# Attention with two rotated halves: one projection of 128 features instead of a doubled one, halves of the rotation in two tiles, key masks by head

## The diff under test

Each head's 8 features of q and of k are projected once: two projections of 128 columns a chunk instead of four. The rotation now multiplies the same silu tile by the cosines into one tile and by the sines into another, so a 32-row group of either tile holds one half of the rotation of four heads. The energies of the four heads of a group become a sum of two matmuls over the halves, accumulated in PSUM, each with weights of 32 rows and 128 columns (4 heads of 32 keys). The keys are masked by head: three masks by ScalarE and one by VectorE, where there were two by ScalarE. The silu tile is used as two buffers by turns, the angles are computed for one tile and shifted by pi/2, and the loop over groups is now the inner one.

```diff
 def project(b, c):
-    for i in range(4):
+    for i in range(2):
         mm = pe.matmul(QK_BANK[:, i * P:(i + 1) * P], wqk[:, i, :], xt[c][:], start=True, stop=True)
...
 def energy(b, c):
     wait(pe, masked_ready, m + 1)
+    wait(pe, last_head_masked, m + 1)
     for j in range(KB):
-        for g in range(G):
-            rows = slice(32 * g, 32 * g + 32)
-            for a in range(2):
-                mm = pe.matmul(bank[g][64 * a:64 * a + 64, span(j)],
-                               km[c % 2][rows, a, j, :, :].rearrange("p x m -> p (x m)"),
-                               roped[c][rows, 2 * a, KW * j:P], start=True, stop=True)
+        for a in range(2):
+            for g in range(G):
+                rows = slice(32 * g, 32 * g + 32)
+                mm = pe.matmul(bank[g][:, span(j)], km[c % 2][rows, a, j, :, :].rearrange("p r m -> p (r m)"),
+                               roped[c][rows, 2 * a, KW * j:P], start=(a == 0), stop=(a == 1),
+                               skip_group_check=True)
...
 def silus(b, c):
+    half = slice(2 * (c % 2), 2 * (c % 2) + 2)
-    wait(act, roped_ready, m)
-    act.activation(silu[:].rearrange("p i s -> p (i s)"), QK_BANK, ACT.Silu).then_inc(silu_ready, 1)
+    wait(act, roped_ready, m - 1)
+    act.activation(silu[:, half, :].rearrange("p i s -> p (i s)"), QK_BANK[:, 0:2 * P],
+                   ACT.Silu).then_inc(silu_ready, 1)
...
 def mask_keys(b, c):
-    for x in range(2):
-        op = act.activation(km[c % 2][:, :, :, x, :],
+    for r in range(R - 1):
+        op = act.activation(km[c % 2][:, :, :, r, :],
                             roped[c][:, 1:4:2, :].rearrange("p a (j m) -> p a j m", m=KW), ACT.Copy,
-                            scale=const("pairmask")[:, x:x + 1])
+                            scale=const("headmask")[:, r:r + 1])
...
 def rope(b, c):
     dve.tensor_tensor(roped[c][:].rearrange("p (a i) s -> p a i s", a=2),
-                      silu[:].rearrange("p (a i) s -> p a i s", a=2),
+                      silu[:, 2 * (c % 2):2 * (c % 2) + 2, :].unsqueeze(1).broadcast_to(by_half),
                       rot[:, :, c * P:(c + 1) * P].unsqueeze(2).broadcast_to(by_half), ALU.mult
                       ).then_inc(roped_ready, 1)
+
+def mask_last_head(b, c):
+    m = CH * b + c
+    wait(dve, roped_ready, m + 1)
+    wait(dve, energy_done, m - 1)
+    dve.tensor_scalar(km[c % 2][:, :, :, R - 1, :],
+                      roped[c][:, 1:4:2, :].rearrange("p a (j m) -> p a j m", m=KW),
+                      const("headmask")[:, R - 1:R], None, ALU.mult).then_inc(last_head_masked, 1)
...
 # VectorE's chunk of stage B
     if not first:
         gate_stats(t - 1)
+    if not (last and c > 1):
+        mask_last_head(b + (c + 2) // CH, (c + 2) % CH)
     if not (last and c > 0):
         rope(b + (c + LAG) // CH, (c + LAG) % CH)
```

More of the change, by code:

```diff
@@ L37 @@
 H, HD = 16, 8
-FEAT = 2 * HD
 G, R = 4, H // 4
@@ L68 @@
 _at = 0
-for _name, _width in (("ident", P), ("causal", BLOCKS), ("before", P), ("ones", P), ("pos", S), ("pairmask", 2), ("phase", 1), ("blockdiag", 2 * P), ("slot", SLOT_TILES), ("expert", E),
+for _name, _width in (("ident", P), ("causal", BLOCKS), ("before", P), ("ones", P), ("pos", S), ("headmask", R), ("blockdiag", P), ("slot", SLOT_TILES), ("expert", E),
                       ("minus_half", 1), ("pad", PT), ("pad_row", PT * PR), ("result", NT)):
@@ L89, in constant_table @@
     put("pos", np.arange(S)[None, :])
[L90 to L95, removed]
+    put("headmask", p // HD % R == np.arange(R)[None, :])
+    put("blockdiag", p // HD == R * (n % G) + n // 32)
     put("slot", MT * np.arange(SLOT_TILES)[None, :])
@@ L122, in known, with build @@
     return isinstance(n, int) and n == value
-def build(nc, x, wv_router, g1t, g2, wq2, wk2, theta2, wo, norm_rows, experts, consts, out):
+def build(nc, x, wv_router, g1t, g2, wq, wk, theta, wo, norm_rows, experts, consts, out):
     rows_sorted = nc.dram_tensor("rows_sorted", (ROWS, ROW), F32, kind="Internal").ap()
@@ L169, in build @@
         g2_sb = sb("g2_sb", [HD, D])
-        wqk = sb("wqk", [P, 4, P])
-        theta_sb = sb("theta_sb", [P, 2])
+        wqk = sb("wqk", [P, 2, P])
+        theta_sb = sb("theta_sb", [P, 1])
         wo_sb = sb("wo_sb", [P, D])
@@ L192, in build @@
         roped = [sb(f"roped{c}", [P, 4, P]) for c in range(SLOTS_B)]
-        km = [sb(f"km{h}", [P, 2, KB, 2, KW]) for h in range(2)]
+        km = [sb(f"km{h}", [P, 2, KB, R, KW]) for h in range(2)]
         ring_w_all = sb("ring_w_all", [P, RING * WROW])
@@ L257, in build @@
             "picks_ready ranks_done ranks_read gaps_ready exp_ready scattered")
-        vmask_zeroed, qk_done, silu_ready, roped_ready, masked_ready, vg_done, vg_ready = sems(
-            "vmask_zeroed qk_done silu_ready roped_ready masked_ready vg_done vg_ready")
+        vmask_zeroed, qk_done, silu_ready, roped_ready, masked_ready, last_head_masked, vg_done, vg_ready = sems(
+            "vmask_zeroed qk_done silu_ready roped_ready masked_ready last_head_masked vg_done vg_ready")
         kt_done, ktok_ready, energy_done, energy_ready, o_done, oT_ready = sems(
@@ L309, in _ @@
             sp.dma_start(cst[:], consts).then_inc(consts_loaded, 16)
-            sp.dma_start(theta_sb[:], theta2).then_inc(theta_loaded, 16)
+            sp.dma_start(theta_sb[:], theta).then_inc(theta_loaded, 16)
             for b in range(1, 3):
@@ L317, in _ @@
                 load_x(b)
-            for dst, src in ((wcat[:, 0:D], wv_router[:, 0:D]), (wqk[:, 0:4:2, :], wq2), (wqk[:, 1:4:2, :], wk2),
+            for dst, src in ((wcat[:, 0:D], wv_router[:, 0:D]), (wqk[:, 0, :], wq), (wqk[:, 1, :], wk),
                              (wo_sb[:], wo), (norm_sb[:], norm_rows)):
@@ L909, in angles @@
             def angles(i):
+                sines, turns0 = rot[:, 1, :], turns[:, 1, :]
                 wait(dve, rot_step, i)
-                if i < 2:
-                    op = dve.tensor_scalar(rot[:, i, :], const("pos"), theta_sb[:, i:i + 1], None, ALU.mult)
+                if i == 0:
+                    op = dve.tensor_scalar(sines, const("pos"), theta_sb[:, 0:1], None, ALU.mult)
+                elif i == 1:
+                    op = dve.tensor_scalar(turns0, sines, float(1 / (2 * np.pi)), magic, ALU.mult, ALU.add)
                 elif i == 2:
[L915 to L919, removed]
+                    op = dve.tensor_scalar(turns0, turns0, magic, None, ALU.subtract)
+                elif i < 6:
+                    op = dve.scalar_tensor_tensor(out=sines, in0=turns0, scalar=-(part1, part2, part3)[i - 3], in1=sines,
                                                   op0=ALU.mult, op1=ALU.add)
+                elif i == 6:
+                    op = dve.tensor_scalar(rot[:, 0, :], sines, float(np.pi / 2), None, ALU.add)
                 elif i == 7:
-                    op = dve.tensor_scalar(rot[:], rot[:], const("phase"), None, ALU.add)
+                    op = dve.tensor_scalar(turns, rot[:], float(np.pi), -two_pi, ALU.is_gt, ALU.mult)
                 elif i == 8:
-                    op = dve.tensor_scalar(turns, rot[:], float(np.pi), -two_pi, ALU.is_gt, ALU.mult)
-                elif i == 9:
                     op = dve.tensor_tensor(rot[:], rot[:], turns, ALU.add)
@@ L1044, in keep_state @@
                 wait(dve, o_done, CH * b + c)
-                dve.tensor_tensor(state_sb[c % 2][:].rearrange("p a w -> p (a w)"), S_BANK[:, 0:2 * P],
-                                  const("blockdiag"), ALU.mult).then_inc(state_ready, 1)
+                dve.tensor_tensor(state_sb[c % 2][:], S_BANK[:, 0:2 * P].rearrange("p (a w) -> p a w", a=2),
+                                  const("blockdiag").unsqueeze(1).broadcast_to([P, 2, P]), ALU.mult).then_inc(state_ready, 1)
             for i in range(B + CHOICE_LAG + 2):
@@ L1056, in _ @@
                     op.then_inc(count_w_ready, 1)
-                if i < 11:
+                if i < 10:
                     angles(i)
@@ L1062, in _ @@
                     rope(0, (i - 14) // 2)
+                if i in (15, 17):
+                    mask_last_head(0, (i - 15) // 2)
             def attention():
@@ L1180, in _ @@
                                       ).then_inc(combine_step if k < K - 1 else combined, 1)
-_INS = ["x", "wv_router", "g1t", "g2", "wq2", "wk2", "theta2", "wo", "norm_rows", "experts", "consts"]
+_INS = ["x", "wv_router", "g1t", "g2", "wq", "wk", "theta", "wo", "norm_rows", "experts", "consts"]
 def kernel(L0_attn_x, L0_attn_Wq, L0_attn_Wk, L0_attn_Wv, L0_attn_Wo, L0_attn_G1, L0_attn_G2, L0_attn_gamma,
@@ L1192, in arr @@
         return np.asarray(a)
-    def twice(w):
-        w = arr(w).reshape(D, G, 2, 2, 1, HD).transpose(0, 2, 1, 3, 4, 5)
-        return np.ascontiguousarray(np.broadcast_to(w, (D, 2, G, 2, 2, HD)).reshape(D, 2, P))
-    theta = arr(L0_attn_theta).reshape(G, 2, 2, 1, HD).transpose(1, 0, 2, 3, 4)
-    theta = np.broadcast_to(theta, (2, G, 2, 2, HD)).reshape(2, P).T
     up = arr(L0_ffn_Wup)
```

(6 more changed lines are left out.)

## The computation

```python
def _lrpe(t, theta):                       # t: (b, h, n, 8)
    ang = theta * idx                      # idx: 0 .. n-1
    return jnp.concatenate([t * jnp.cos(ang), t * jnp.sin(ang)], axis=-1)   # 16 features a head
...
q = jax.nn.silu(x @ Wq); k = jax.nn.silu(x @ Wk); v = x @ Wv
q, k, v = (split(q), split(k), split(v))   # 16 heads of 8
q = _lrpe(q, theta); k = _lrpe(k, theta)
energy = jnp.einsum('bhnd,bhmd->bhnm', q, k) * mask      # causal, no softmax
out = jnp.einsum('bhnm,bhmd->bhnd', energy, v)
out = layernorm((out @ Wo) * sigmoid(x @ G1 @ G2)) * gamma + beta
```

## Baseline

| what | value |
|---|---|
| median of 3 runs | 839.05 us (837.87 to 839.23) |
| the profiled execution | 838.22 us, span 836.4 us |
| mean granted TensorE clock | 0.946 |
| TensorE matmul busy | 748.8 us, 90% of the span |
| TensorE weight loads busy | 691.1 us, 83% |
| VectorE busy | 468.6 us, 56% |
| ScalarE busy | 374.1 us, 45% |
| GpSimd busy | 491.1 us, 59% |
| chain that ended last | TensorE 81%, DMA 8%, VectorE 6%, GpSimd 3% |

### One profiled run, no edit

The page is one execution under the profiler, slowest core; times in us unless marked ns, Lnnn a source line. Parts: engine busy times, 40 slices in busy tenths (PEclk is TensorE's granted clock), DMA queues, the critical chain, the costliest instruction groups (busy, mean ns, idle before and its releaser), DMA issues.

```text
span 836.4 us, 30480 instructions
## 1 busy us (share of the span) xinstructions
PE 748.8 (90%) x10982; PEld 691.1 (83%) x10982; DVE 468.6 (56%) x1375; ACT 374.1 (45%) x971; POOL 491.1 (59%) x595
## 2 busy tenths in 40 slices
PE   2897999999999999959999999999999999999400
PEld 2886989889899989858999999999999999999400
DVE  5967766676666666653444444444444444443286
ACT  4774445555454555524444444444444444444100
POOL 4423877787768777608656566665666656656400
PEclk9966999999999999979999999999999999999855
DMA  6622433333333333345777777877787777775399
GB/s 194 191 101 64 139 97 94 96 79 95 95 90 82 93 97 90 86 147 204 243 234 234 236 246 235 246 235 237 225 263 241 246 234 248 238 244 180 103 379 349
DMA packets 151425, 151.20 MB, mean 181 GB/s; under 512 B 50640, under 2 KB 128352, under 8 KB 151392
## 3 DMA queue, kind: packets, MB, share of 16 engines
q1 hardware_dynamic: 137760, 121.69, 48.8%
q0 software_dynamic: 13632, 29.09, 9.8%
HBM read 109.07 MB, written 41.65 MB: 180 GB/s over the span
## 4 chain that ended last, share of the span: by engine, by line
PE 81%; DMA 8%; DVE 6%; POOL 3%; issue 1%; ACT 1%; SPq 1%; POOLq 0%; DVEq 0%; ACTq 0%
PE bank L696 21%; PE bank L685 10%; PE e_banks L685 10%; PE e_banks L573 8%; PE bank L558 7%; PE bank L644 5%; DMA big<-y_rows 4%; PE bank L563 4%; PE bank L651 3%; PE bank L639 3%; PE e_banks L675 3%; PE bank L627 2%; PE bank L581 2%; DMA route_buf<-rows_sorted 2%; PE e_banks L549 1%; POOL out_rstd L431 1%
## 5 line engine op out<-in xcount | busy, mean ns | idle before, releaser
L511 POOL DMA_INDIRECT y_rows<-route_buf x216 | 211.1, 977 | 67.8 <-issue 65.2
L498 POOL DMA_INDIRECT rows_sorted<-big,pos_slot x192 | 187.5, 976 | 61.3 <-issue 60.5
L696 PEld LDWEIGHTS bank<-ring_w_all,energy_sb 128*128 128x128 f32 x1728 | 209.8, 192 | 5.5
L696 PE MATMUL bank<-ring_w_all,energy_sb 128*128 128x128 f32 x1728 | 210.2, 275 | 0.0
L1145 DVE TENSOR_TENSOR route_buf<-bank,ring_w_all 128x256 f32<-128x256 f32 x108 | 45.8, 424 | 220.0 <-PE bank L696 220.0
L842 ACT ACTIVATE energy_sb<-e_banks,ring_w_all 128x256 f32<-128x256 f32 x216 | 90.6, 471 | 118.3 <-PE e_banks L685 117.2
L842 ACT ACTIVATE energy_sb<-bank,ring_w_all 128x256 f32<-128x256 f32 x216 | 90.5, 471 | 111.6 <-PE bank L685 110.5
L1018 DVE TENSOR_TENSOR energy_sb<-e_banks,cst 128x640 f32<-128x640 f32 x128 | 99.5, 819 | 53.1 <-PE e_banks L573 50.0
L685 PE MATMUL e_banks<-silu,ring_w_all 128*128 128x256 f32 x432 | 103.5, 383 | 0.0
L685 PE MATMUL bank<-silu,ring_w_all 128*128 128x256 f32 x432 | 102.3, 380 | 0.0
L685 PEld LDWEIGHTS e_banks<-silu,ring_w_all 128*128 128x128 f32 x432 | 78.8, 192 | 8.7
(11 more groups left out here) (119 smaller groups left out, 885.9 us busy)
## 6 DMA issues: line engine op xcount, KB each, us to landing
ring_w_all<-experts SPq DMA_DIRECT2D x108, 578.0 KB, 3.8
route_buf<-rows_sorted SPq DMA_DIRECT2D x108, 130.0 KB, 3.1
big<-y_rows SPq DMA_DIRECT2D x16, 768.0 KB, 8.3
ring_w_all<-x SPq DMA_DIRECT2D x16, 256.0 KB, 2.8
kept_T<-ring_w_all SPq DMA_DIRECT2D x16, 256.0 KB, 2.1
xt<-kept_T SPq DMA_DIRECT2D x64, 64.0 KB
kept_v<-v_sb SPq DMA_DIRECT2D x64, 64.0 KB
vmask<-kept_v SPq DMA_DIRECT2D x256, 16.0 KB
```

The costliest lines, as they stand in the source:

```text
L498: pool.indirect_dma_start(rows_sorted, bass.IndirectOffsetOnAxis(pos_slot[:, k, t:t + 1], 0), big_rows[:, t, :], None).then_inc(scattered, 16)
L511: pool.indirect_dma_start(y_rows, bass.IndirectOffsetOnAxis(ring_x[j][:, c, D:D + 1].bitcast(U32), 0), ring_y[j][:, c, :], None).then_inc( ...
L696: mm = pe.matmul(bank[6 + j % 2][:, c * D:(c + 1) * D], hid[j % 2][:, f, c * P:(c + 1) * P], ring_w[j][:, W_DOWN + f * D:W_DOWN + (f + 1) ...
```

## A guess before measuring

TensorE was taken to bound stage B: 0.85 us lost in energies against 0.55 us gained from projections, net +0.3 us a chunk times some 62 chunks, +18 us, so 857 us, range 825 to 884.

## Measured

Change in run time: +2.8%.

The kernel after takes 863.88 us (median of 4 runs, 859.21 to 865.85) against 838.7 us: a ratio of 1.0281, 95% interval 1.0255 to 1.0307. The change makes it slower by about 25 us.

A forecast was written before the change was run, and what follows sets the result against it.

The forecast's parts named there:

- The loss in the energies: Stage B energies: wider weight loads take likeliest 1.8 us instead of about 0.95, costing about 0.85 us a chunk.
- that bracket: Stage B energies: 96 to 136 ns a full-width pair, 16 pairs a row group, giving 1.5 to 2.2 us.
- The upper end: Projections in stage B: a pair with 128 weight columns was taken to cost 136 ns.
- The lower end: Router pair streaming 12 columns: 139 ns at a clock near 0.69, scaled to some 96 ns at full clock.
- The gain from the projections: Stage B projections: removing 4 of 8 instructions in 1.09 us saves TensorE 0.55 us a chunk.
- The sum: Stage B: energies' loss less projections' gain, net +0.3 us a chunk over some 62 chunks, +18 us.
- The masks: Stage B: VectorE's extra mask, 0.35 us a chunk, and ScalarE's third, 0.5 us, stay off the path.
- The other side: Stage B: loads hide behind streams, energies stay near 1.0 us, scatters then hold stage C; 823 us, faster at 0.27.

## Looking back

### Why the prediction was right, and where its sizes were off

**The outcome.** The forecast was slower, 857 us in a range of 825 to 884; 863.9 us was measured, slower by 25 us. It argued that stage B (64 chunks of attention) is bound by TensorE, that two projections less give back about half a microsecond a chunk, and that weights of 128 columns instead of 64 make the energies lose more than that. The way and its cause came out so; that TensorE alone bounds the kernel before did not, and both terms of the sum were off.

**The main cause** is the width of the weight loads in the energies. With 32 rows and 128 columns a load lasts 187 ns where one with 64 columns lasted 131 ns, and each row group of the array (32 rows) gets through its 16 load and matmul pairs of a chunk at 112 ns a pair however short the streams are (128 columns down to 32): 1.92 us a chunk against 0.95 us. With only the columns of the weights cut to 64 in the kernel after, the pairs sped up to 58 ns as the streams shortened, the energies fell to 1.36 us and the kernel took 839.3 us instead of 863.9. The other 0.4 us of the energies came back only when the two halves of the rotation also wrote to different column halves of the array (0.98 us, 834.6 us), so eight tiles side by side instead of four are the smaller part of the cause. Accumulation in PSUM was no part of it (with weights of 64 columns, 1.36 us with it and without it), nor the new order of the loops, without which the kernel took 877.2 us.

The Trainium skill, "TensorE: Matmul & The Clock Gate", section "LDWEIGHTS (loading the stationary operand)", says that a load's time goes with its columns and not with its rows, so that a 32x128 load takes as long as a 128x128 one. The trace agrees: 187 ns for 32x128 in the energies and 192 ns for 128x128 in the projections. By the same section's figure (columns divided by 1.2, in ns) 128 and 64 columns would be an estimated 107 and 53 ns; a row group's pairs took 112 and 58 ns when loads bounded them, and the measured values are the ones to use.

**The loss in the energies** was put at 0.85 us a chunk, from full-width pairs at 96 to 136 ns; it is 0.97 us. Both ends of that bracket were misread, to opposite sides, and that it held the measured pace was in part luck. The upper end is a projection piece divided by its count, with time at its edge in it; one projection pair more costs 111 ns (below). The lower end is a router pair of 139 ns scaled by the clock of a longer stretch, 0.69; in its own stretch of the kernel before the granted clock was 0.78 (the number before the last two), a mean of the two levels of 1.2 and 2.4 GHz, which makes it 108 ns at full clock, an estimate:

```profile
63.28:64.39 1.11, 1.11 (x10) 1.11 (x9) 0.00 (x0) 0.59 (x1) 0.00 (x0) 0.78 0.10 15
```

So pairs with 128 weight columns cost 108 to 112 ns in three places, and 16 of them and the end of the piece are the 1.92 us.

**The gain from the projections** was put at 0.55 us, half of a piece of eight instructions in 1.09 us. That piece follows the energies directly and includes time at its edge that remains when half of the instructions go. Where the transposes of the keys stand between, the same eight took 0.89 us in the kernel before (first line below); in the kernel after, four directly behind the energies take 0.64 us (second line) and 0.45 us elsewhere:

```profile
175.30 0.89 PE bank L558 x8
153.75 0.64 PE bank L555 x4
```

With the two projections put back alone the kernel took 889.4 us, 25.6 us more, and their piece of the chain grew from 0.45 to 0.89 us: 0.44 us a chunk. This term was 0.11 us too large.

**The sum.** The loss of 0.97 us in the energies less the 0.44 us of the projections would be +0.53 us a chunk; the chunk grew from 4.58 to 5.0 us, +0.42. The step of the forecast that failed here is that TensorE, busy 219.7 of 220 us, alone bounds the stage. SyncE's queue stores each chunk's values, waits for the store to land, then issues four masked loads and a key load. In the kernel before one turn of this loop took 4.6 us on the mean, as long as a chunk, and between 140 and 320 us the queue waited for no engine, only for its own store to land (49.1 us in 38 waits); in the kernel after it waits for TensorE as well (17.4 us in 24 waits). TensorE's own pieces of the chain come to less in the kernel before: its shortest chunks of the four kinds (first, middle and last ones of a sequence have different work) take 4.71, 4.71, 4.12 and 4.27 us, 4.45 on the mean, so 0.13 us a chunk was lost there. In the kernel after they take 5.22, 5.23, 4.64 and 4.88 us, 4.99 on the mean, which is the whole chunk. So TensorE's work grew by 0.54 us a chunk, of which 0.13 went into time that had been lost, and the rest made the stage 26.1 us longer and the span 25.8 us. The net of +18 us was short by 8.

Most of the lost time of the kernel before shows as a pause of about 0.2 us between two weight loads within the energies, in 17 of the 43 chunks that start between 140 and 340 us. Where it falls, the loads (second count) are idle for part of 0.16 us, and the matmuls still count as busy throughout:

```profile
192.57:192.73 0.16, 0.16 (x26) 0.16 (x15) 1.00 0.11 17
192.73:192.89 0.16, 0.16 (x18) 0.10 (x8) 1.00 0.14 41
```

The kernel after has no such pause in 40 chunks. The program waits for nothing there, and why the time was lost at that place is not shown.

**The masks.** The fourth mask (343 ns on VectorE) and the third of ScalarE stayed off the path, as forecast: between 140 and 360 us the chain of waits of the kernel after runs through TensorE alone.

**The other side.** The forecast's strongest way to a faster kernel was 823 us, with only the scatters as a floor. This was wrong. With energies of 0.98 us and two projections less the kernel took 834.6 us, with as many chunks in the same time as before: SyncE's loop held it. Only when two of the four masked loads were left out as well did the chunk fall to 4.1 or 4.2 us and the kernel to 0.976 of the time before (825.7 us on another chip, where the kernel before took 847.3 us), which is 819 us for a kernel before of 839.1 us; then the scatters, the last of which started at 355 us, set the start of stage C. With that loop in place, energies as fast as before and two projections less brought 4 us.

### What to carry to other kernels

Price a change of matmul shapes by the weight columns each row group must take in, beside the columns streamed: many short matmuls with wide weights run at the pace of the loads. Fewer projections don't pay where they widen weights that were running side by side. Take the price of one instruction more from two pieces of different count, not from a piece divided by its count. And before putting a number on a gain, look for a queue whose loop is as long as the busy engine's: an engine busy for all of a stretch may still be paced by another.

### What was not expected of the hardware

- In a row group of 32 rows, streams into two different column halves overlap (0.98 us for 64 pairs) and streams into the same half don't (1.36 us). Loads of 64 columns in one row group went at 58 ns a pair where streams were short, and those of 128 columns at 112 ns with any stream.
- The order of the pairs matters with full-width weights: with the two matmuls of one row group behind each other the energies took 2.14 us, with the row groups by turns 1.92 us.
- A PE busy share of 99.9% (219.7 of 220 us) went with a stage that did not become shorter when 0.44 us a chunk were taken from TensorE. Matmuls that overlap in the records hide short stalls, such as the pause of 0.2 us between loads.
